# Masked dynamic depthwise convolution: the last batch keeps two tiles fewer, and its taps are made during the third batch's last tiles

## The edit

The last batch keeps 19 tiles, not 21. So 29 of its tiles are pooled in passing; the two new ones go to the slots behind tile 27's of the third batch. The two tiles that are no longer kept (19 and 20) are loaded again at the third batch's last turn, into the slots of that batch's tiles 43 and 44. The last batch's hidden layer and taps are made in PSUM banks of their own (the halves that lie free in batch 2's convolution), and moved forward: the group sums after tile 45 has begun on VectorE, the hidden layer after tile 46 and the taps after tile 47 on TensorE and ScalarE, all before the first tile of the last batch starts. The last three kept tiles of each batch are pooled at two turns behind the tile that they replace, not three.

```diff
+EXTRA = 2
+def keep_of(b):
+    return KEEP - EXTRA if b == B - 1 else KEEP
...
 def ring(m):
     k = m if m < LEAD else (m - LEAD) % PASS
-    return place(0, KEEP + k)
+    return place(0, HELD + 1 + m - OTHERS if m >= OTHERS else KEEP + k)
...
-        todo = [("pass", b + 1, m) for m in range(LEAD, OTHERS)]
+        todo = [("pass", b + 1, m) for m in range(LEAD, TPB - keep_of(b + 1))]
...
-        for r in range(KEEP):
+        for r in range(keep_of(b + 1)):
...
+    at[FIRST_L - 1] += [("again", B - 1, j) for j in range(-EXTRA, 0)]
...
+HASTE = 3
...
-                at[(b - 1) * TPB + min(S + m + LATE, TPB - 1)].append(x)
+                late = LATE - (m >= keep_of(b) - HASTE)
+                at[(b - 1) * TPB + min(S + m + late, TPB - 1)].append(x)
...
+        last_ps = [ps[:, k * BANK:(k + 1) * BANK] for ps in held_ps for k in range(2)]
+        def net_ps(b):
+            return last_ps if b == B - 1 else [hid_ps] + taps_ps
...
-                    if b == B - 1:
+                    if b == B - 1 and m < 0:
+                        freed(FIRST_L - LEAD + m)
+                    elif b == B - 1:
                         freed(late_turn(m))
...  (ScalarE)
                 if k < ZS:
-                    act.wait_ge(done, FIRST_L)
+                    act.wait_ge(done, FIRST_L - ZS + k + 1)
+                    if k < ZS - 1:
+                        act.wait_ge(edge_done, FIRST_L - ZS + k + 2)
...
+                if n == FIRST_L - 2:
+                    hidden(b + 1)
...
+                elif n == FIRST_L - 1:
+                    for part in range(3):
+                        set_taps(b + 1, part)
+                    begin(n + 1)
+                    store(n)
                 elif last_of_batch:
                     hidden(b + 1)
                     store(n)
                     set_taps(b + 1, 0)
                     begin(n + 1)
-                    if n + 1 == FIRST_L:
-                        set_taps(b + 1, 1)
-                        set_taps(b + 1, 2)
...  (TensorE)
-                if i == TPB - 1 and n < NT - 1:
+                if n == FIRST_L - 2:
+                    net_hidden(b + 1)
+                elif n == FIRST_L - 1:
+                    for part in range(3):
+                        net_taps(b + 1, part)
+                elif i == TPB - 1 and n < NT - 1:
                     net(b + 1)
...  (VectorE)
-                if n % TPB == TPB - 1 and n < NT - 1:
+                if n == FIRST_L - 1 - EXTRA:
+                    sum_groups(B - 1)
+                elif n % TPB == TPB - 1 and n < FIRST_L - 1:
                     sum_groups(n // TPB + 1)
```

More of the change, by code:

```diff
@@ L70 @@
 HELD_AT = 5
+EXTRA = 2
 assert TPB % S == 0 and (OTHERS - LEAD) % PASS == 0 and PASS == 2 * LEAD and LEAD + EARLY + LATEST < KEEP
+def keep_of(b):
+    return KEEP - EXTRA if b == B - 1 else KEEP
 def place(b, i):
-    if b == B - 1 and i >= KEEP:
+    if b == B - 1 and i >= keep_of(b):
         return 1 + XO + (i - KEEP) % LIVE
@@ L83, in ring @@
     k = m if m < LEAD else (m - LEAD) % PASS
-    return place(0, KEEP + k)
+    return place(0, HELD + 1 + m - OTHERS if m >= OTHERS else KEEP + k)
 def other(m):
+    if m >= OTHERS:
+        return KEEP - EXTRA + m - OTHERS
     return {HELD - KEEP: TPB - 1, OTHERS - 1: HELD}.get(m, KEEP + m)
@@ L288, in conv_load @@
             b, i = n // TPB, n % TPB
-            return LANDS["keep", b, i] if i < KEEP else LANDS["again", b, i - KEEP]
+            return LANDS["keep", b, i] if i < keep_of(b) else LANDS["again", b, i - KEEP]
         def above(n):
@@ L328, in wait_place @@
                             freed((b - 1) * TPB + m - 2 * LEAD)
+                    elif m >= OTHERS:
+                        freed((b - 1) * TPB + HELD + 1 + m - OTHERS - S)
                     else:
@@ L341, in wait_place @@
                         pooled_by_all(("pass", b + 1, OTHERS - PASS + m))
+                    elif b == B - 2 and 0 <= KEEP + m - HELD - 1 < EXTRA:
+                        pooled_by_all(("pass", b + 1, KEEP + m - HELD - 1 + OTHERS))
                     else:
@@ L426, in pool @@
                 to = sums[:, i // TPG, i % TPG:i % TPG + 1]
-                if KEEP - LATEST <= i < KEEP:
-                    to = late_sums[:, i - KEEP + LATEST:i - KEEP + LATEST + 1]
+                if kind == "keep" and i >= keep_of(b) - LATEST:
+                    k = i - keep_of(b) + LATEST
+                    to = late_sums[:, k:k + 1]
                 x_t = slot(slot_of(what))
@@ L452, in hidden @@
                 for lo in (0, HI):
-                    act.activation(h_sb[lo:lo + HID, :], hid_ps[lo:lo + HID, 0:1], ACT.Relu,
+                    act.activation(h_sb[lo:lo + HID, :], net_ps(b)[0][lo:lo + HID, 0:1], ACT.Relu,
                                    scale=GAMMA[lo:lo + HID, :], bias=SHIFT[lo:lo + HID, :]).then_inc(h_set, 1)
@@ L458, in set_taps @@
                 act.wait_ge(taps_full, 3 * b + part + 1)
-                act.activation(taps[:, b % 2, lo:hi], taps_ps[part][:, 0:hi - lo], ACT.Copy).then_inc(taps_set, 1)
+                act.activation(taps[:, b % 2, lo:hi], net_ps(b)[1 + part][:, 0:hi - lo], ACT.Copy).then_inc(taps_set, 1)
             def bring_back(b):
@@ L487, in start_last @@
                 g = n % TPB // TPG
-                if n % TPG == 0:
-                    act.wait_ge(taps_set, TAPS_SET * (B - 1) + (1 if g == 0 else TAPS_SET))
+                if n % TPG == 0 or n == FIRST_L + 1:
+                    act.wait_ge(taps_set, TAPS_SET * (B - 1) + (1 if n == FIRST_L else TAPS_SET))
                 s, lands = conv_load(n)
@@ L586, in net_taps, with net_hidden @@
                 for k in range(first, end):
-                    last = mm(taps_ps[part][:, k - first:k - first + 1], w2_sb[lo:lo + HID + 1, k % KH, :],
+                    last = mm(net_ps(b)[1 + part][:, k - first:k - first + 1], w2_sb[lo:lo + HID + 1, k % KH, :],
                               h_sb[lo:lo + HID + 1, :], True, True)
                 last.then_inc(taps_full, 1)
[L591 to L595, removed]
+            def net_hidden(b):
                 pe.wait_ge(summed, b + 1)
-                late_group = (KEEP - 1) // TPG
+                late_group = (keep_of(b) - 1) // TPG
                 cols = [(g, group_sums[:, g:g + 1]) for g in range(GPB)]
@@ L602, in net @@
                         if k == GPB:
-                            pe.wait_ge(pooled, ORDER["keep", b, KEEP - 1] + 1)
-                        last = mm(hid_ps[lo:lo + HID, 0:1], w1_sb[:, g, :], v, k == 0, k == len(cols) - 1)
+                            pe.wait_ge(pooled, ORDER["keep", b, keep_of(b) - 1] + 1)
+                        last = mm(net_ps(b)[0][lo:lo + HID, 0:1], w1_sb[:, g, :], v, k == 0, k == len(cols) - 1)
                 last.then_inc(hid_full, 1)
+            def net(b):
+                if b:
+                    pe.wait_ge(done, b * TPB - 1)
+                    keep_warm(taps_ps[0], 8)
+                net_hidden(b)
                 keep_warm(taps_ps[0], 2)
                 net_taps(b, 0)
[L608 to L611, removed]
                 keep_warm(hid_ps, 2)
@@ L706, in sum_groups @@
             def sum_groups(b):
-                dve.wait_ge(pooled, ORDER["keep", b, KEEP - 1 - LATEST] + 1)
+                dve.wait_ge(pooled, ORDER["keep", b, keep_of(b) - 1 - LATEST] + 1)
                 if b:
@@ L737, in _ @@
                 add_tap(ob[:, AF:], x_n[:, AF - W:FREE - W], n, 1).then_inc(b_tap1, 1)
-                if n % TPB == TPB - 1 and n < NT - 1:
+                if n == FIRST_L - 1 - EXTRA:
+                    sum_groups(B - 1)
+                elif n % TPB == TPB - 1 and n < FIRST_L - 1:
                     sum_groups(n // TPB + 1)
+                    if n // TPB + 1 == B - 2:
+                        first = keep_of(B - 1) - LATEST
+                        dve.wait_ge(summed, n // TPB + 2)
+                        V.memset(sums[:, first // TPG, first % TPG:first % TPG + LATEST], 0.0)
                 dve.wait_ge(b_tap1, n + 1)
```

## The program it belongs to

```python
x: (4, 192, 256, 256) float32
pooled = x.mean(axis=(2, 3))
t = relu(gamma * (pooled @ w1.T - running_mean) * rsqrt(running_var + 1e-5) + beta)
wt = (t @ w2.T + b2).reshape(4 * 192, 1, 3, 3) * MASK     # MASK: taps 0..3 of 9 stay
out = depthwise_conv(x, wt, padding=1) + bias             # one filter per batch and channel
```

## Where the time went without the edit

| | |
|---|---|
| median of 3 runs | 1255.75 us (1253.61 to 1257.2) |
| the profiled execution, and its span | 1255.37 us, 1253.4 us |
| VectorE busy | 920.9 us (73%) |
| ScalarE busy | 841.1 us (67%) |
| TensorE busy | 990.5 us (79%) |
| GpSimd busy | 204.5 us (16%) |
| mean rate of DMA | 411 GB/s, 514.55 MB |
| loads of one tile | 283 of 1024.0 KB, median 19.7 us from issue to landing |
| stores of one tile | 168 of 1024.0 KB (outs), median 9.3 us |

### Profiler output for the unedited kernel

One profiled execution on the slowest core, in us unless ns is written; L12 is line 12 of the kernel. 1 busy time (PEld: TensorE's weight loads), 2 busy tenths in 40 slices (PEclk: granted clock), 3 DMA queues, 4 the chain that ended last, 5 costly groups with the idle time before them and its releaser, 6 DMA issues.

```text
span 1253.4 us, 8111 instructions
## 1 busy us (share of the span) xinstructions
PE 990.5 (79%) x2566; PEld 452.9 (36%) x2566; DVE 920.9 (73%) x792; ACT 841.1 (67%) x846; POOL 204.5 (16%) x88
## 2 busy tenths in 40 slices
PE   0004999896788899899598899988958889888886
PEld 0003544342333543344243354434323345333332
DVE  0000888894787878788487878878848787999997
ACT  6888788642666778854366677874356677777774
POOL 0000000000000000000000000000000004999997
PEclk9999999999899999999799999999979998999998
DMA  9999999999999999999999999999999993999998
GB/s 395 423 421 420 384 417 428 426 426 425 429 425 426 405 401 427 426 426 427 426 426 427 423 400 416 427 427 426 426 426 428 425 386 151 383 424 427 426 427 333
DMA packets 70698, 514.55 MB, mean 411 GB/s; under 512 B 7936, under 2 KB 8704, under 8 KB 9088
## 3 DMA queue, kind: packets, MB, share of 16 engines
q1 hardware_dynamic: 42864, 312.71, 60.1%
q10 hardware_dynamic: 27792, 201.34, 38.1%
HBM read 312.69 MB, written 201.33 MB: 410 GB/s over the span
## 4 chain that ended last, share of the span: by engine, by line
DMA 59%; DVE 19%; ACT 14%; issue 5%; PE 2%; SPq 0%; DVEq 0%; ACTq 0%
DMA out_dram<-outs 38%; DMA slots<-x_dram 21%; ACT outs L482 8%; DVE tile_ps L723 5%; ACT slots L438 5%; DVE outs L723 4%; DVE outs L726 3%; DVE slots L726 3%; PE tile_ps L573 2%; DVE tile_ps L753 2%; DVE outs L745 1%; ACT outs L481 1%; SPq L355 0%; DVE outs L760 0%; DVE slots L760 0%
## 5 line engine op out<-in xcount | busy, mean ns | idle before, releaser
L573 PE MATMUL tile_ps<-slots,mats 128*128 128x510 f32 (+3 forms) x2160 | 936.4, 588 | 127.2 <-DVE outs L745 104.0
L723 DVE SCALAR_TENSOR_TENSOR outs<-slots,taps,outs 128x1020 f32<-128x1020 f32 (+1 forms) x432 | 553.9, 1282 | 179.4 <-ACT outs L482 168.7
L573 PEld LDWEIGHTS tile_ps<-slots,mats 128*128 128x128 f32 x2160 | 406.5, 193 | 648.1 <-issue 642.0
L438 ACT ACTIVATE slots<-slots 128x2048 f32<-128x2048 f32 x184 | 349.5, 1900 | 93.9 <-DMA slots<-x_dram 93.9
L482 ACT ACTIVATE outs<-slots,weights_sb,taps 128x2040 f32<-128x2040 f32 x144 | 298.4, 2072 | 0.0
L481 ACT ACTIVATE outs<-weights_sb 128x8 f32<-128x8 f32 x144 | 30.5, 212 | 244.1 <-DMA out_dram<-outs 233.0
L402 POOL TENSOR_SCALAR_AFFINE_SELECT mats<-taps 128x128 f32<-128x128 f32 x34 | 15.9, 488 | 1023.2 <-PE tile_ps L573 557.0
L745 DVE TENSOR_TENSOR outs<-outs,tile_ps 128x1024 f32<-128x1024 f32 x144 | 174.8, 1214 | 6.7 <-PE tile_ps L573 6.3
L573 PE MATMUL tile_ps<-weights_sb 128*48 128x144 f32 x164 | 26.1, 317 | 115.8 <-ACT tile_ps L435 111.3
L414 POOL TENSOR_TENSOR outs<-outs,slots 128x1792 f32<-128x1792 f32 x24 | 96.2, 4007 | 14.2 <-DVE outs L726 13.7
L503 ACT ACTIVATE slots<-slots,weights_sb,taps 128x2040 f32<-128x2040 f32 x47 | 97.6, 2077 | 0.0
(11 more groups left out here) (45 smaller groups left out, 101.0 us busy)
## 6 DMA issues: line engine op xcount, KB each, us to landing
slots<-x_dram SPq DMA_DIRECT2D x283, 1024.0 KB, 19.7
out_dram<-outs ACTq DMA_DIRECT2D x168, 1024.0 KB, 9.3
out_dram<-slots ACTq DMA_DIRECT2D x23, 1024.0 KB, 13.7
slots<-x_dram SPq DMA_DIRECT2D x7, 2048.0 KB, 28.5
out_dram<-slots ACTq DMA_DIRECT2D x2, 512.0 KB, 5.7
halo<-x_dram SPq DMA_DIRECT2D x12, 64.0 KB, 20.9
weights_sb<-weights_dram SPq DMA_DIRECT2D x1, 461.5 KB, 24.6
```

The source lines that it names most:

```text
L438: act.activation(x_t, x_t, ACT.Copy, accum_out=to).then_inc(pooled, 1)
L573: return nc.tensor.matmul(out_ap, lhsT, rhs, start=start, stop=stop)
L723: return V.scalar_tensor_tensor(o, xr, tap(n, k), o, ALU.mult, ALU.add)
```

## Timing with the edit

The kernel needs nearly the same time, 0.30% more.

The changed kernel takes 1261.01 us (median of 19 runs, 1257.41 to 1263.68) beside 1256.77 us for the kernel before (19 runs, 1253.61 to 1260.28): ratio 1.0030, 95% interval 1.0021 to 1.0039, so it is slower by about 0.3%. The profiled execution took 1262.63 us, its span is 1260.9 us. It moved 516.65 MB, two tiles more than before.

What follows compares the result with a forecast made beforehand. Bounds: full DMA up to the third batch's last tiles, then VectorE's chain from the last batch's first tile. The sum was 1255.75 - 6.7 + 4.9 = 1253.95, with a little of the loads absorbed 1253.5 us, between 1247 and 1259.

Steps and rivals of the forecast that it cites:

- the likeliest case: For the whole kernel: a time within 0.3% of the kernel before, chance 0.43; faster 0.36, slower 0.21.
- the sum: Kernel time before, less the hole's gain, plus the two loads: 1255.75 - 6.7 + 4.9 = 1253.95 us.
- the two loads: Two new 1024 KB pooling loads where the DMA is full, before the third batch's last tiles: 2.45 us each, 4.9 us.
- the hole: 12.42 us between batch 2's last tile and the last batch's first, with DMA at 0 GB/s; to shrink to 5.7.
- the strongest way to slower: Sooner pooling: ScalarE waits 2.45 us at each of the last three kept tiles, stores behind; loss 7.3, about 1261 us.
- the early taps: Pooling, net and taps leave the gap before the last batch's first tile: 6.7 us off the path.
- Past the hole: From the last batch's first tile on, all shifts with VectorE's chain, one tile every 4.17 us.

## Looking back

### Why the prediction was wrong

**The outcome.** A time of 1253.5 us, between 1247 and 1259, was forecast, with a time within 0.3% as the likeliest case. It came to 1261.01 us beside 1256.77 us for the kernel before, 0.3% slower. (1.0 us of the distance is the start of the sum: it began from 1255.75 us, the median of three runs.) The main cause is the sooner pooling of the last three kept tiles of each batch. It puts two poolings into one turn of ScalarE (its work around one tile), ahead of that turn's store, and the second waits for a load that has not landed: the store of a tile that is done stays in ScalarE's order for 2.4 to 4.4 us at the ends of batches 0 and 1, and for 7.0 us in batch 2. There are only three output buffers, so the start of the tile three further on waits for that store to land: with the sooner pooling put alone into the kernel before it came 11.1 to 12.3 us after the end of the tile whose buffer it takes, with the store moved ahead of the second pooling 9.3 to 10.7 us, and in the kernel before 9.0 to 10.6. Put alone into the kernel before, the sooner pooling cost 4.0 us (ratio 1.0032, 1.0017 to 1.0047); with the store moved between the two poolings it gained instead (ratio 0.9979, 0.9966 to 0.9991). Taken out of the changed kernel, it leaves a kernel as fast as before (ratio 1.0006, 0.9995 to 1.0017).

**The step that failed** is the sum: it held the two loads and the hole at the end of the third batch, and the sooner pooling was no term of it, which puts it at nothing. It was named only as the strongest way to slower, as "ScalarE waits one load's time of 2.45 us at each of the last three kept tiles, with the stores behind it", 7.3 us and about 1261 us. The wait and the held stores are right; the count and the size are not, and that its 1261 us is the measured time is luck. The sooner pooling cost 3.1 us (what its removal gave back) to 4.0 us (put in alone), not 7.3; that the early taps brought less than forecast about made up the difference. It is not three tiles of one batch end but one doubled turn at each of three batch ends, because the rule applies to all batches and not to the last alone. What would have shown it is the order of ScalarE's work: in the kernel before each of these turns has one pooling, so moving three of them up by one turn must leave one turn with two.

**The two loads** were put at 4.9 us, two transfers at the full rate. Alone they measured 2.3 us (ratio 1.0017, 1.0004 to 1.0029). That the stretch before the hole pays for them is right: in the trace the step of 3.6 us comes at tile 29 of batch 2. The size was too large; how much of the rest the DMA's idle time behind 1026 us absorbs, one trace doesn't settle.

**The early taps** were put at 6.7 us, as what they take out of the hole, the stretch between the third batch's last tile and the last batch's first. In the changed kernel's trace the hole shrank from 12.42 to 6.71 us, 5.7 us, near the estimate. Yet without the sooner pooling they gave back only 1.6 us by the medians (1259.58 to 1257.94 us), hardly clear of the noise. Part of the shortfall is a new wait: TensorE makes the hidden layer before the products of tile 47, the third batch's last; the hidden layer waits 2.32 us for the last pooling, and after that idle time TensorE ran at a granted clock of 0.50; tile 47's products took 8.05 us instead of 5.42, and VectorE waited 1.51 us for them. What the early taps bring with the sooner pooling in place no pair of runs shows by itself; by subtraction (the whole change 1261.01 us, the sooner pooling alone 1261.31, the two loads 2.3) it is by estimate 2.6 us, less than the sooner pooling costs. How the rest divides stays open; the intervals are about 1.5 us wide to either side. The forecast also read the hole as one in which the DMA moves nothing; over the whole 12.42 us it moved 84 GB/s, and nothing only in the last part. The sum does not use this.

**Past the hole** the forecast held: from the first tile of the last batch to the end of the span it was 203.70 us before and 203.15 us after, so every delay of that tile goes into the time.

### What to carry to other kernels

Where one engine both computes and issues stores, read its order turn by turn before moving work forward: a step sooner for some items doubles up a turn, and whatever stands behind the doubled work in that order, a store above all, inherits its waits. Whether that costs depends on who needs the buffer next: follow it to the next tile's start. Put the issue of a finished result ahead of any work that may wait for a load. And where a rule in the scheduler applies to every batch, price it at every batch, not only where the change is aimed.

### What the runs showed of the hardware that was not expected

A store that stands behind a pooling in ScalarE's order goes out when the pooling begins, not when it ends: 721.95 against 721.94 us in the changed kernel, 1024.75 against 1024.74 us. What holds it is the pooling's wait for its load (and the pooling before it), not its own 1.9 us. The Trainium skill, in "Advanced Engine Details and Errata", section "Sequencer and Instruction Queues", has the sequencer push an engine instruction into a queue, where it waits until its semaphores are ready. The rows agree with this in so far as the store goes out while the pooling still runs; that the store is held until the pooling has begun, the section does not say.

A delay of tile 44's store by 3.5 us went with a DMA share of 0.95 over 38 us, against 1.00 with that store on time, although the next store was late in both (1.4 and 1.7 us). The kernel with the two loads alone had 0.96 there without a held store, so most of the 0.05 may be the spread of single traces. That the loads could not fill in because they wait for slots that only finished tiles free is argued from the order of the work, not shown.

One trace is a poor measure of 0.2%: four kernels with the same instructions up to the end of batch 1 (but for one of 0.06 us on VectorE) had its last tile done at 732.66, 735.32, 735.32 and 731.78 us.
